# Set-up of a graph network kernel: zeros in packets of twelve rows, node features by rows behind them, node parts stored from ScalarE's queue

**Trace summary.** The page is one execution under the profiler, slowest core; times in us unless marked ns, Lnnn a source line. Parts: engine busy times, 40 slices in busy tenths (PEclk is TensorE's granted clock), DMA queues, the critical chain, the costliest instruction groups (busy, mean ns, idle before and its releaser), DMA issues. The chain is left out here.

```text
span 4142.4 us, 48965 instructions
## 1 busy us (share of the span) xinstructions
PE 2099.0 (51%) x14483; PEld 1293.6 (31%) x14483; DVE 2619.7 (63%) x4729; ACT 878.9 (21%) x1649; POOL 2213.7 (53%) x2224
## 2 busy tenths in 40 slices
PE   2345444544454444444444554443661466666775
PEld 2122222222222222222222222222661355556673
DVE  5455555555555555555555555553668899996776
ACT  2111111111111111111111111110112455550002
POOL 0456656565555656655655665662115555555552
PEclk7777677677767777776777777776896555558998
DMA  9322222222222222222222222224792599989992
GB/s 304 94 75 77 76 74 76 75 76 75 75 75 75 76 74 76 76 74 75 76 75 75 76 76 74 76 60 148 284 359 78 186 306 305 304 298 370 409 402 94
DMA packets 219404, 601.78 MB, mean 145 GB/s; under 512 B 96175, under 2 KB 113455, under 8 KB 206615
## 3 DMA queue, kind: packets, MB, share of 16 engines
q1 hardware_dynamic: 147914, 385.44, 29.4%
q0 software_dynamic: 67488, 210.15, 13.8%
q10 hardware_dynamic: 3861, 4.33, 0.4%
HBM read 403.92 MB, written 195.84 MB: 145 GB/s over the span
## 5 line engine op out<-in xcount | busy, mean ns | idle before, releaser
L1085 POOL DMA_INDIRECT region_rows<-x_space,pos x1664 | 1621.1, 974 | 1096.3 <-DVE x_space L1036 614.9
L1032 DVE TENSOR_TENSOR ps_agg<-ps_cnt,x_space 128x512 f32<-128x512 f32 x208 | 145.6, 700 | 689.6 <-ACT x_space L871 638.8
L871 ACT CAST x_space<-ps_cnt 128x512 bf16<-128x512 f32 x208 | 121.9, 586 | 2032.1 <-remote 1130.7
L943 PE MATMUL ps_cnt<-ident,rest 128*128 128x128 f32 x832 | 178.2, 353 | 694.9 <-DVE rest L1027 503.0
L936 PE MATMUL ps_fx<-in_t,w_wf 128*128 128x512 f32 x208 | 193.8, 1031 | 538.5 <-ACT in_t L861 485.7
L943 PEld LDWEIGHTS ps_cnt<-ident,rest 128*128 128x128 f32 x832 | 117.1, 177 | 923.5 <-issue 923.5
L1016 DVE TENSOR_REDUCE rank<-masked 128x8 f32<-128x784 f32 x208 | 324.0, 1558 | 21.4
L906 PE MATMUL ps_th<-x_space,w_wf 128*128 128x512 f32 x416 | 289.6, 788 | 9.9 <-DMA x_space<-rbf 9.9
L1457 POOL TENSOR_TENSOR agg<-x_space,agg 128x576 f32<-128x576 f32 x131 | 179.2, 1368 | 143.5 <-ACT agg L1437 143.5
L929 PE MATMUL ps_fx<-window,x_space 128*64 128x512 bf16 x1248 | 240.0, 505 | 0.0
L936 PEld LDWEIGHTS ps_fx<-in_t,w_wf 128*128 128x128 f32 x208 | 47.9, 286 | 607.5 <-ACT in_t L861 531.2
(11 more groups left out here) (247 smaller groups left out, 4598.1 us busy)
## 6 DMA issues: line engine op xcount, KB each, us to landing
tmp_space<-region_rows SPq DMA_DIRECT2D x98, 882.0 KB, 6.4
run_rows<-agg SPq DMA_DIRECT2D x98, 873.0 KB
x_space<-key_rows SPq DMA_DIRECT2D x98, 576.0 KB
x_space<-rbf SPq DMA_DIRECT2D x104, 512.0 KB
tmp_space<-rel_rows SPq DMA_DIRECT2D x104, 512.0 KB
region_rows<-x_space,pos POOLq DMA_INDIRECT x1664
region_rows<-x_space SPq DMA_DIRECT2D x1, 14259.0 KB, 82.4
x_space<-part_rows SPq DMA_DIRECT2D x208, 48.0 KB
```

Source lines behind the costliest of these rows:

```text
L943: last = e.transpose(ps_cnt[:, t * P:(t + 1) * P], product[:, t * P:(t + 1) * P], ident[:, :])
L1032: e.tensor_tensor(left, msg, rows_b[j][:, :, 0:D], ALU.subtract).then_inc(r1, 1)
L1085: e.indirect_dma_start(out=region_rows, out_offset=bass.IndirectOffsetOnAxis(ap=pos[j][:, t:t + 1], axis=0), in_=rows_f[j][:, t, :], in_of ...
```

**Timings so far.**

| what | us |
|---|---|
| time, median of three runs | 4131.76 |
| lowest and highest | 4129.32, 4164.79 |
| the profiled execution's own time | 4144.21 |
| its span in the profile | 4142.4 |
| the part stores' issue in the timeline begins at | 84.53 |
| first instruction of `sorted_messages` in the timeline | 111.71 |

**Reference program.**

```python
# layer 0
Wxh = x @ Wl.T + bl
f_ij = silu(rbf @ Wf1.T + bf1) @ Wf2.T + bf2
agg = segment_sum(f_ij * Wxh[j], i, num_segments=n_nodes)
x1 = layernorm(x + layernorm(x + agg) * gamma + beta)
# layer 1
agg = segment_sum(x1[src] * edge_weight[:, None], dst, num_segments=n_nodes)
out = layernorm(x1 + relu((agg + x1) @ W1 + b1) @ W2 + b2)
```

**Modification.** The zeros for a region are laid out as 32 pieces of twelve rows where there were 128 pieces of three rows, and are read from partitions 0 to 31. The node features come from the host laid out by partition, are loaded behind the zeros, and are waited for in `region_sums` (and in the unused branch `reload`) and no longer at the end of set-up. The part stores are issued from ScalarE's queue, each two groups behind the casts, and ScalarE waits for them at the end of set-up.

```diff
+ZP = 32
...
-        FZ = (CAP - KEEP) // P * RW // 2
+        ZROWS = (CAP - KEEP) // ZP
+        FZ = ZROWS * RW // 2
...
-                    e.dma_start(xs[:, :, :], x.rearrange("(b p) d -> p b d", p=P)).then_inc(s_x, 16)
 
                     e.wait_ge(s_zero, 1)
+                    zero_rows = fill_zeros[0:ZP, :]
                     regions = region_rows[0:(NB - 1) * STRIDE, :].rearrange("(b r) w -> b r w", r=STRIDE)[:, KEEP:CAP, :]
-                    e.dma_start(regions.rearrange("b (p k) w -> p b (k w)", p=P),
-                                fill_zeros[:, None, :].broadcast_to([P, NB - 1, FZ])).then_inc(s_fill, 16)
-                    e.dma_start(region_rows[(NB - 1) * STRIDE:(NB - 1) * STRIDE + CAP, :].rearrange("(p c k) w -> p c (k w)", p=P, k=FZ // (RW // 2)),
-                                fill_zeros[:, None, :].broadcast_to([P, CAPT // (FZ // (RW // 2)), FZ])).then_inc(s_fill, 16)
+                    e.dma_start(regions.rearrange("b (p k) w -> p b (k w)", p=ZP),
+                                zero_rows[:, None, :].broadcast_to([ZP, NB - 1, FZ])).then_inc(s_fill, 16)
+                    last_region = region_rows[(NB - 1) * STRIDE:(NB - 1) * STRIDE + CAP, :]
+                    e.dma_start(last_region.rearrange("(p c k) w -> p c (k w)", p=ZP, k=ZROWS),
+                                zero_rows[:, None, :].broadcast_to([ZP, CAP // (ZP * ZROWS), FZ])).then_inc(s_fill, 16)
                     e.dma_start(run_rows[NB * CAP:NB * CAP + TAIL, :], fill_zeros[0:TAIL, 0:SW // 2].bitcast(BF16)).then_inc(s_fill, 16)
-                    for g in range(GN):
-                        e.wait_ge(w_lo, g + 1)
-                        e.dma_start(part_rows[g * T * P:(g + 1) * T * P, :].rearrange("(b p) w -> p b w", p=P),
-                                    wxh[:, g * T:(g + 1) * T, :, :].rearrange("p b c d -> p b (c d)")).then_inc(w_parts, 16)
+                    e.dma_start(spaces[1][:, 0:NBP * D], x).then_inc(x_in, 16)
                     e.wait_ge(s_fill, 48)
-                    e.wait_ge(s_x, 16)
-                    e.wait_ge(w_parts, 16 * GN)
...
+                    def store(g):
+                        e.wait_ge(w_lo, g + 1)
+                        e.dma_start(part_rows[g * T * P:(g + 1) * T * P, :].rearrange("(b p) w -> p b w", p=P),
+                                    wxh[:, g * T:(g + 1) * T, :, :].rearrange("p b c d -> p b (c d)")).then_inc(w_parts, 16)
...
                         if g:
                             middle_part(g - 1)
+                        if g >= 2:
+                            store(g - 2)
                     middle_part(GN - 1)
+                    store(GN - 2)
+                    store(GN - 1)
...
+                    e.wait_ge(w_parts, 16 * GN)
...
+    def nodes_by_row(a):
+
+        a = np.concatenate([a, np.zeros((NBP * P - n_nodes, D), a.dtype)])
+        return np.ascontiguousarray(a.reshape(NBP, P, D).transpose(1, 0, 2).reshape(P, NBP * D))
...
-        "x": np.concatenate([x, np.zeros((NBP * P - n_nodes, D), x.dtype)]),
+        "x": nodes_by_row(x),
```

More of the change, by code:

```diff
@@ L364, in program @@
         first = stage_sems(1)
-        s_const, s_in, s_x, s_zero, s_fill, s_d, s_pool, s_meta, s_ends, s_rel, s_bad, s_sum, s_keys, s_rep = (
-            first(f"s_{k}") for k in ("const", "in", "x", "zero", "fill", "d", "pool", "meta", "ends", "rel", "bad", "sum", "keys",
+        x_in = sem("x_in")
+        s_const, s_in, s_zero, s_fill, s_d, s_pool, s_meta, s_ends, s_rel, s_bad, s_sum, s_keys, s_rep = (
+            first(f"s_{k}") for k in ("const", "in", "zero", "fill", "d", "pool", "meta", "ends", "rel", "bad", "sum", "keys",
                                       "rep"))
@@ L586, in _ @@
                     e.wait_ge(in_, 48)
+                    e.wait_ge(x_in, 16)
                     if layer == 0:
```

**Outcome.** The kernel now needs 0.57% more time.

The change made the kernel slower: 4163.84 us, the median of 19 runs (4145.97 to 4175.34), against 4137.08 us for the kernel before in as many runs. The ratio is 1.0057, with a 95% interval of 1.004 to 1.0073. That is about 24 us; the two medians lie 27 us apart. The profiled execution took 4158.1 us, its span 4156.2 us.

A forecast was written before the change was run, and what follows sets the result against it. The prediction held that transfers bound set-up. It counted 19 + 7 us won for the fill, less about 6 us for held casts and 15 us for a 32-partition source: 5 us won, from 4131.76 to 4127 us, range 4104 to 4152.

The forecast's parts named there:

- no more than 36.8 us could be won there: Set-up: from VectorE's last set-up instruction at 74.9 us to set-up's end at about 111.7 us, 0.9% of 4131.76.
- the fill starts 19 us sooner: Region fill in set-up: without the node feature load ahead it can start some 19 us sooner, at about 18 us.
- longer packets bring 7 us: Region fill: packets four times as long may cut it from about 51 us to 44 us, counted as 7 us.
- The rate taken as the goal, 334 GB/s: Region fill: longer packets may bring it from 285 GB/s to the 334 GB/s seen at 50 to 60 us.
- the allowance of 15 us for a source of 32 partitions: Region fill: about 15 us given back because the zeros are read from 32 partitions, not 128.
- the 44 us that was reckoned for the fill: Region fill: 14.6 MB in 44 us at 334 GB/s, where it took about 51 us at 285 GB/s.
- The allowance of 6 us for held casts: ScalarE's queue in set-up: about 6 us given back because a full queue of part stores holds the casts behind it.
- the same 26 us of gain: Region fill: the 19 us of earlier start plus the 7 us of longer packets, before the two allowances.
- The strongest way to the other side: Set-up: fill at half of 285 GB/s ends near 120 us, ScalarE's work waits; set-up ends some 20 us later, 4152 us.

The follow-up runs named there:

- the best version: The change with zeros from every fourth partition and part stores from SyncE's queue: ratio 0.9949 to the kernel before; set-up ends at 85.17 us, before 111.71.

**Why the prediction was wrong.**

The forecast was a gain of 5 us, to 4127 us; measured was a loss of 24 to 27 us, to 4163.84 us. The main cause of the measured outcome is the place from which the zeros are read. From partitions 0 to 31 the fill of 14.6 MB took 73 us, 199 GB/s, where it took 51 us from all 128 partitions before. With nothing changed but the choice of the 32 partitions, every fourth one instead of the first 32, it took 43 us and the kernel took 0.997 of the time before instead of 1.0057. With the new fill alone put into the kernel before, the time was 1.0053 of it, as large a loss as that of the whole change.

The Trainium skill (SBUF — State Buffer, "Door 1: The DMA port swizzle") states that partitions 0 to 31 reach 8 of 16 ports, with an asymptote of about 218 GB/s, while bits 2 to 4 and bit 6 of the partition's number choose the port. The traces agree: 205 GB/s while little but the fill ran, and 408 to 418 GB/s in all with 32 partitions that differ in all four bits. The port itself is the page's account; the runs show the rate and that the choice of partitions sets it.

The second cause is the queue of the part stores. Each store is issued by the engine that also does the casts, and while the long transfers of SyncE's queue ran, single issues of ScalarE were not taken for 9 to 20 us. From 70 to 80 us both queues moved 423 packets, those of the fill 4704 bytes long and those of the stores 384. With the stores alone moved back to SyncE the first scatter came 18.4 us sooner, and 14.7 us sooner when the zeros came from every fourth partition.

By the first scatter of the next stage the loss of 22.7 us can be split in two ways; each goes from kernel to kernel, so its parts sum to the loss by themselves. One way: with the zeros from every fourth partition and the stores from SyncE the change gains 23.9 us on the kernel before, the first 32 partitions then cost 28.2 us and ScalarE's stores 18.4 us. The other way: the new fill alone costs the kernel before 21.6 us, the node features laid out by partition and moved behind it win 17.3 us, and ScalarE's stores cost 18.4 us.

Point by point:

- That set-up was bound by transfers, and that no more than 36.8 us could be won there, held: VectorE was done 37 us before set-up ended, and the best version won 26.5 us of set-up.
- That the fill starts 19 us sooner without the features ahead of it held: it could start at 17.7 us instead of 37.5 us, and with the slow fill on both sides the move of the features was worth 17.3 us.
- That longer packets bring 7 us is not shown by itself. From every fourth partition the fill took 43 us, 8 us under the 51 of before, but no run has long packets from all 128 partitions. The rate taken as the goal, 334 GB/s, was moreover that of all transfers in its window and not of the fill.
- The step that failed is the allowance of 15 us for a source of 32 partitions, which did not ask which 32. Against the 44 us that was reckoned for the fill, it took 73 us, so the source cost 29 us; the direct comparison of the two sources says 28 to 32 us by the first scatter. This term alone turns the forecast gain of 5 us into a loss of 8 to 12 us.
- The allowance of 6 us for held casts was too small as well: 15 to 18 us. That short packets take turns with long ones, and that a full queue holds the casts, was right. But the loads of the next features stood behind the stores in the same queue too, so TensorE ran dry (a wait of 25.8 us). The load of the node features, now behind the fill, may have prolonged the hold; no run moves it alone. With both allowances as measured, 28 and 18 us, the same 26 us of gain become a loss of about 20 us.
- The strongest way to the other side, a fill at half its rate with ScalarE's stores and casts waiting behind it, named the two mechanisms that acted, and its 20 us came near to the 24. That was in part luck: its end of the fill, 120 us, was wrong. The fill landed at 91 us, and it was the held computation, up to 131.6 us, that then ended set-up. Its time, 4152 us, stood at the very end of the range.
- About 5 us of the distance between forecast and time are not the change's: the forecast started from 4131.76 us, the median of three runs, and the kernel before took 4137.08 us in 19.

**What to carry to other kernels.**

Before packets are made longer by using fewer partitions, look at which partitions are left: here every fourth partition cost nothing (408 to 418 GB/s in all), and the first 32 ran at half that (205 GB/s). Stores of many short packets should not be issued from an engine that has computation behind it while long packets are in flight in another queue: here the engine stood up to 20 us until an issue was taken, while with loads of 2 KB rows alone in its queue an issue took 0.33 us beside the same fill. A full DMA share in the profile is no proof of a good rate (1.02 went with 214 GB/s, 1.03 with 417): read GB/s beside it.

**What was not expected of the hardware.**

A source of 32 partitions was no handicap at all when every fourth partition was taken: 417 GB/s in all, over the 334 GB/s of the kernel before in its window of 50 to 60 us, and the fill in 43 us. And a small load shares the fate of what runs beside it: a tile of 256 KB landed in 6.3 us beside packets of three rows, and in 24.1 us beside packets of twelve rows from the slow source with part stores in its own queue. With those stores back on SyncE it took 14.7 us beside the same slow fill, and 10.0 us when the zeros came from every fourth partition. Two queues with work took turns packet by packet, 423 to 423 in ten us, so the queue of short packets got 16 GB/s of 215.
